# Cross attention on one core: sixteen squares-moving transfers of a group shared between SyncE's and ScalarE's queues

**Trace summary.** The page is one execution under the profiler, slowest core; times in us unless marked ns, Lnnn a source line. Parts: engine busy times, 40 slices in busy tenths (PEclk is TensorE's granted clock), DMA queues, the critical chain, the costliest instruction groups (busy, mean ns, idle before and its releaser), DMA issues.

```text
span 666.2 us, 10507 instructions
## 1 busy us (share of the span) xinstructions
PE 564.4 (85%) x3380; PEld 511.1 (77%) x3380; DVE 434.9 (65%) x477; ACT 363.9 (55%) x643; POOL 412.3 (62%) x204
## 2 busy tenths in 40 slices
PE   8677879789986998979987998979896989779665
PEld 7566779688876888878877887868786978679565
DVE  4646777568684777568684875768684877458303
ACT  3426566457664557357664566447664657347312
POOL 5006457677666758576666756775766768477643
PEclk9867999979997999889998998989999999779777
DMA  6174655875568655776568654777659654764551
GB/s 174 31 154 109 156 143 119 188 179 139 132 137 180 157 143 114 170 178 155 140 129 189 161 145 99 164 178 156 148 115 197 168 140 112 166 161 104 132 118 35
DMA packets 111326, 95.18 MB, mean 143 GB/s; under 512 B 69526, under 2 KB 90162, under 8 KB 111282
## 3 DMA queue, kind: packets, MB, share of 16 engines
q1 hardware_dynamic: 109518, 93.30, 61.1%
q10 hardware_dynamic: 1764, 1.26, 0.7%
HBM read 15.40 MB, written 0.46 MB: 24 GB/s over the span
## 4 chain that ended last, share of the span: by engine, by line
SPq 54%; PE 22%; issue 8%; DMA 7%; DVE 6%; ACT 1%; POOL 1%; ACTq 0%; DVEq 0%
SPq L316 50%; DMA wt_lo<-turned 6%; PE misc L505 5%; DVE turned L734 3%; PE scores L430 3%; PE scores L431 2%; PE scores L432 2%; PE pv L518 2%; PE pv L520 2%; PE pv L519 2%; SPq L297 2%; SPq L288 2%; DVE neg_max L716 2%; DMA ctx_in<-in_ctx_dram 1%; DVE attended L769 1%
## 5 line engine op out<-in xcount | busy, mean ns | idle before, releaser
L362 POOL TENSOR_TENSOR wt_lo<-wt_lo,wt_hi 128x1024 fp32r<-128x1024 f32 (+2 forms) x144 | 354.1, 2486 | 227.4 <-ACT wt_hi L670 227.4
L734 DVE STREAM_TRANSPOSE turned<-weights 128x1536 f32<-128x1536 f32 (+1 forms) x104 | 184.0, 1770 | 103.3 <-DMA wt_lo<-turned 85.6
L716 DVE TENSOR_REDUCE neg_max<-scores 128x1 f32<-128x1446 f32 x104 | 172.3, 1657 | 75.4 <-PE scores L432 74.7
L670 ACT ACTIVATE wt_hi<-wt_lo 128x1024 fp32r<-128x1024 f32 (+2 forms) x144 | 146.6, 1084 | 100.5 <-DMA wt_lo<-turned 100.5
L518 PE MATMUL pv<-wt_hi,ctx_hi 128*128 128x256 f32 (+2 forms) x552 | 173.1, 314 | 27.7 <-POOL wt_lo L362 19.9
L520 PE MATMUL pv<-wt_lo,ctx_hi 128*128 128x256 f32 (+2 forms) x552 | 164.6, 298 | 0.0
L519 PE MATMUL pv<-wt_hi,ctx_lo 128*128 128x256 f32 (+2 forms) x552 | 164.4, 298 | 0.0
L629 ACT ACTIVATE weights<-scores,neg_max 128x964 f32<-128x964 f32 x104 | 110.2, 1060 | 73.8 <-DVE neg_max L716 73.8
L518 PEld LDWEIGHTS pv<-wt_hi,ctx_hi 128*128 128x128 f32 x552 | 108.1, 196 | 40.7 <-POOL wt_lo L362 20.7
L430 PE MATMUL scores<-ctxT_hi,q_hi 128*128 128x482 f32 x312 | 123.8, 397 | 5.2 <-ACT weights L629 2.8
L431 PE MATMUL scores<-ctxT_lo,q_hi 128*128 128x482 f32 x312 | 122.3, 392 | 0.0
(11 more groups left out here) (92 smaller groups left out, 377.4 us busy)
## 6 DMA issues: line engine op xcount, KB each, us to landing
wt_lo<-turned SPq DMA_DIRECT2D x576, 96.0 KB, 2.4
wt_lo<-turned SPq DMA_DIRECT2D x128, 144.0 KB, 3.7
recip_rows<-recip_line SPq DMA_DIRECT2D x40, 128.0 KB, 3.6
ctx_in<-in_ctx_dram SPq DMA_DIRECT2D x7, 704.0 KB
wt_lo<-turned SPq DMA_DIRECT2D x64, 48.0 KB, 2.1
recip_rows<-recip_line SPq DMA_DIRECT2D x8, 192.0 KB, 5.3
ctx_in<-in_ctx_dram ACTq DMA_DIRECT2D x1, 704.0 KB
recip_line<-recip SPq DMA_DIRECT2D x40, 1.0 KB, 4.4
```

Source lines behind the costliest of these rows:

```text
L362: pool.tensor_tensor(low, low.bitcast(F32), piece_of(wt_hi[g % 2], g, piece).bitcast(F32), ALU.subtract).then_inc(wt_lo_done, 1)
L670: act.activation(piece_of(wt_hi[g % 2], g, piece), piece_of(wt_lo[g % 3], g, piece).bitcast(F32), ACT.Copy).then_inc(wt_hi_done, 1)
L716: dve.tensor_reduce(neg_max[:, t:t + 1], src[:, :, 0:CW], AX.XY, ALU.max, negate=True)\
L734: dve.transpose(target, source).then_inc(squares_turned, 1)
```

**Starting point.**

| what | value |
|---|---|
| time, median of three runs | 667.95 us (662.29 to 677.08) |
| the profiled execution's own time | 668.01 us |
| its span | 666.2 us |
| TensorE busy | 564.4 us (85%) |
| VectorE busy | 434.9 us (65%) |
| GpSimd busy | 412.3 us (62%) |
| ScalarE busy | 363.9 us (55%) |
| transfers' packets on queue q1, share of 16 DMA engines | 61.1% |
| mean granted TensorE clock | 0.928 of full speed |

**Computes.**

```python
qh = (q @ W_qs).reshape(B, Lq, N_HEAD, K_DIM)
kh = (k @ W_ks).reshape(B, k.shape[1], N_HEAD, K_DIM)
vh = (v @ W_vs).reshape(B, v.shape[1], N_HEAD, V_DIM)
attn = jnp.einsum('bqhd,bkhd->bhqk', qh, kh) / temperature
attn = jax.nn.softmax(attn, axis=-1)
out = jnp.einsum('bhqk,bkhd->bqhd', attn, vh).reshape(B, Lq, N_HEAD * V_DIM)
x = out @ fc_w + fc_b + residual
mu = jnp.mean(x, axis=-1, keepdims=True)
var = jnp.mean(jnp.square(x - mu), axis=-1, keepdims=True)
return (x - mu) * jax.lax.rsqrt(var + LN_EPS) * ln_g + ln_b
```

**Modification.** SyncE issues the first 12 of a group's 16 squares-moving transfers and ScalarE the last four, behind the exponentials of the tile that follows the group. The order of the 16 is rotated: in the first four every source quadrant and every target quadrant comes once. The store of a group's reciprocals, which stood ahead of the 16, now stands behind SyncE's first four. Data, sizes and the buffers are the same.

```diff
--- before.py
+++ after.py
@@ -36,6 +36,10 @@
 PROJ_STEP = 6
 SIDE = {2: ("q", 0), 5: ("q", 1), PROJ_STEP: ("proj", 0), 8: ("ctxT", 0), 9: ("ctxT", 1), 10: ("ctxT", 2),
         11: ("q", 2), 12: ("q", 3)}
+
+
+MOVES = [(q, (q + turn) % QUADS) for turn in range(QUADS) for q in range(QUADS)]
+SP_MOVES = 12
 
 
 PV_BANK, MISC_BANK = 6, 7
@@ -267,6 +271,17 @@
             eng.dma_start(ctx_in[:, 0:FULL, :],
                           ctx[b, 0:P * FULL, :].rearrange("(c p) d -> p c d", p=P)).then_inc(ctx_loaded, 16)
 
+        def move_square(eng, g, q, k):
+
+            width = SQ * quad_tiles(g, q)
+            if even(g):
+                target = by_quadrant(wt_lo[g % 3], g)[SQ * k:SQ * k + SQ, q, :, :]
+            else:
+                at = quad_start(g, q)
+                target = by_block(wt_lo[g % 3], g)[SQ * k:SQ * k + SQ, :, at:at + width]
+            eng.dma_start(target.bitcast(F32), turned_view(g)[SQ * q:SQ * q + SQ, k, :, 0:width])\
+               .then_inc(moved[g % 3], 16)
+
         @block.sync
         def _(sp):
             half = B // 2
@@ -304,21 +319,13 @@
                 elif not first:
                     sp.wait_ge(pv_done, b * (PIECES * NG) + PIECES * (g - 2))
                 sp.wait_ge(squares_turned, turned_count)
-                source = turned_view(g)
-                for k in range(QUADS):
-                    for q in range(QUADS):
-                        width = SQ * quad_tiles(g, q)
-                        if even(g):
-                            target = by_quadrant(wt_lo[g % 3], g)[SQ * k:SQ * k + SQ, q, :, :]
-                        else:
-                            at = quad_start(g, q)
-                            target = by_block(wt_lo[g % 3], g)[SQ * k:SQ * k + SQ, :, at:at + width]
-                        sp.dma_start(target.bitcast(F32), source[SQ * q:SQ * q + SQ, k, :, 0:width])\
-                          .then_inc(moved[g % 3], 16)
+                for n, (q, k) in enumerate(MOVES[:SP_MOVES]):
+                    if n == QUADS:
+                        store_reciprocals(b, g)
+                    move_square(sp, g, q, k)
 
             def body(b, par, first, last):
                 for g in range(NG):
-                    store_reciprocals(b, g)
                     move_squares(b, g, first)
                     spread_reciprocals(b, g, first)
                     if g == 1 and not last:
@@ -660,6 +667,15 @@
                 act.activation(squared[:, :], y[:, :], ACT.Square, bias=neg_mean[:, 0:1], accum_out=squares[:, :])\
                    .then_inc(squares_ready, 1)
 
+            def move_squares(b, g, first):
+                act.wait_ge(squares_turned, n_tile(b, GROUPS[g].stop - 1))
+                if g >= 3:
+                    act.wait_ge(pv_done, n_piece(b, g - 3, PIECES - 1))
+                elif not first:
+                    act.wait_ge(pv_done, b * (PIECES * NG) + PIECES * (g - 2))
+                for q, k in MOVES[SP_MOVES:]:
+                    move_square(act, g, q, k)
+
             def high_half(b, g, first):
                 act.wait_ge(moved[g % 3], n_moved(b, g))
                 if g >= 2:
@@ -682,6 +698,10 @@
                     elif t == 0:
                         act.wait_ge(filler_set, 5)
                     exponentials(score_set(par, t), b, t, par)
+                    if t == 0 and not first:
+                        move_squares(b - 1, NG - 1, False)
+                    elif t in [group.stop for group in GROUPS]:
+                        move_squares(b, group_of(t - 1), first)
                     if first:
                         for e in LATE.get(t, ()):
                             start(e)
@@ -698,6 +718,7 @@
                             high_half(b - 1 if before(t, g) else b, g, first)
             batches(act, body)
 
+            move_squares(B - 1, NG - 1, False)
             high_half(B - 1, 4, False)
             high_half(B - 1, 5, False)
             act.wait_ge(var_ready, B - 1)
```

**After the run.** Change in run time: -8.3%.

The changed kernel takes 609.5 us, the median of five runs (607.3 to 614.81); the kernel before took 666.95 us (662.29 to 677.08) beside it. The ratio is 0.917, with a 95% interval from 0.9131 to 0.9209: 57 us less. The prediction was 618 us. Medians and the ranges in brackets are of all runs of a kernel and ratios of its fast runs alone, so a ratio can differ in its third digit from the quotient of two medians.

A forecast was written before the change was run, and what follows sets the result against it. SyncE's queue of issues was taken to bound the kernel; 668 us less 65 us saved there (3.7 groups x 2.2 us x 8 sequences) plus 15 us taken back for ScalarE and TensorE gave 618 us, range 590 to 650.

The forecast's parts named there:

- What bounds the kernel: SyncE's queue bounds the kernel: issuing transfers takes 54% of the chain of waits, about 360 of 666.2 us.
- The sum, 65 us saved and 15 given back: Whole kernel: 668 us less 65 from SyncE's queue plus 15 for ScalarE's delays and TensorE's limit, giving 618 us.
- the forecast's two terms: 65 us saved on SyncE's queue; 15 us taken back for ScalarE's four issues and TensorE nearing its limit.
- The 2.2: Gain in us of a group on the chain, rather than 2.7, since sixteen transfers can't land in much under 8.5 us.
- The limit on which parts of a sequence could gain: Only the 45 us per sequence on SyncE's queue, 3.7 groups of 12.2 us, can gain: at most 80 us in all.
- elsewhere on the chain: Part of each sequence's chain of waits outside SyncE's issuing of transfers, put at only 33 us.
- ScalarE's 364 and 128 us: ScalarE's 364 us busy plus 128 us for the four issues per group, put at 74% of the new span.
- The price of the order and the store: Rotated order of the squares' transfers and later store of the reciprocals on SyncE, priced at nothing.
- The way to a slower kernel: ScalarE's four issues delay the next exponentials 2.7 us per group: about 730 us if all 48 count; slower by over 2%, chance 0.06.

**Why the prediction came out as it did.**

The forecast was 618 us in a range of 590 to 650; 609.5 was measured, 57 us under the kernel before.

**The main cause.** The kernel before was bound by SyncE's queue, which issued all sixteen transfers of each group. From the first square's issue to the last one's end it was occupied for 601 of 615 us, 12.5 us for each of 48 groups, and waited for others only 14 us. Moving four of the sixteen issues to ScalarE cut that to 499 us occupied, let 59 us of waits in, and so made this stretch 57 us shorter. The split of the issues alone took 603.8 us; the rotated order and the later store without it took 671.5 us, no gain. Waits that are met already, ahead of SyncE's issues, made its queue long again with no transfer added and squares on both queues: with 15 ahead of each issue it was occupied for 702 us and the kernel took 766.0, with 25 for 874 us and 931.6. Waits of ScalarE and VectorE for landed squares fell from 186 us to 38 with the change and rose to 467 in the slowest of these. TensorE's mean granted clock rose from 0.928 to 0.957 with the change; a queue occupied for all but 14 us leaves that little to explain.

**What bounds the kernel: right.** The step was that SyncE's issues, 54% of the chain of waits, set the pace. They are 4% of it now, and SyncE waits for VectorE instead (24.9 us at the read back of the reciprocals, 16.1 ahead of squares). The Trainium skill ("DMA: Bandwidth & Descriptors", the section on issuing engines not being separate DMA queues) says that starting DMAs on several engines only saves sequencer time in starting them, as all run on the same 16 DMA engines. This case agrees: the packets' time was 412 us before and 399 after, and a transfer's median time to landing rose from 2.6 to 3.2 us. The same section of the Trainium skill also calls that time usually small relative to the DMA itself. Here it wasn't: an issue came every 0.64 us, while the packets of a transfer held the 16 engines for at most 0.53 us (407 us of queue q1 over 768 transfers of squares).

**The sum, 65 us saved and 15 given back: 7 us short, and partly by luck.** The forecast took 2.7 us off SyncE's queue in each group, 128 us in all, let 2.2 us of each of 3.7 groups per sequence reach the end, and took 15 us back for ScalarE and TensorE. The net was 50 us, against 57 measured. The queue lost 102 us and not 128, because what stayed on it held it for longer: a square's issue a mean of 0.67 us instead of 0.64, the reciprocals' store 0.68 instead of 0.40. Of the 102 us 45 came back as waits of SyncE; the runs don't tell how far for ScalarE's issues and how far for another limit, so they don't split the forecast's two terms. ScalarE's issues held its queue for 131 us, as forecast (128). The 2.2 rested on the claim that sixteen squares can't land in much under 8.5 us because of the DMA engines. No run tests that bound, and its 0.53 us for a transfer is an upper one: it counts all of queue q1's 93.3 MB, of which the squares are 79. The limit on which parts of a sequence could gain (45 of 83 us) came from one chain, and a chain names one path: SyncE was occupied for 601 of 615 us, not for 54% of the time. These two errors pull opposite ways, too much taken off the queue and too little of the time allowed to gain, and that the net came near is in part luck. Two figures beside the sum were off: elsewhere on the chain lay 38 us of a sequence, not 33, and ScalarE's 364 and 128 us are 80% of 618, not 74%. Neither enters the sum.

**The price of the order and the store, put at nothing: wrong in part.** The order is free: with the old order and everything else of the change, 609.0 us. The store behind the first four is not, it seems: with split alone, stored ahead, 603.8 us, about 5 us less and with no overlap between the runs, though the two ratios to the kernel before (0.915 and 0.904) have intervals that overlap a little. Where SyncE was still the limit, order and store together made no measurable difference (ratio 1.006, 0.9997 to 1.0123), and that is all that the rows before could have told. The store's issues held SyncE for 33 us behind the first four squares and for 20 ahead of them; whether that is the price wasn't tested.

**The way to a slower kernel, 730 us if four issues on ScalarE delay every group: didn't happen at four, began at eight.** With eight issues on ScalarE the kernel took 660.3 us, 51 more than with four, though hardly anyone waited for squares any more (5.3 and 0.2 us). ScalarE's issues held its queue for 287 us (131 with four), and its wt_hi copies stood behind them for 64 us. Transposes waited 57.0 us for exponentials (19.9 with four) and products 67.4 us for wt_lo (23.6). SyncE's queue was not the limit: from first square to last it waited 231 of 605 us, of the whole span 75.0 us (0.9 with four) for its own store of the reciprocals to land; how much of the 51 us that part makes wasn't separated.

**What to carry to other kernels.**

When the chain of waits runs through one queue's issues and that queue hardly waits for anyone, count issues times their spacing per stage: here that sum was the time of the stage, 601 of 615 us, though the packets of both queues took only 412. Look at the queue's own waits as well as the chain, which gave it 54% only. Move only as many issues as bring that sum under the next limit, because the engine that takes them runs its own list in order; here four of sixteen gave 57 us and eight gave 6. Expect less off the queue than the issues' number says: 102 us here, where four issues of 0.67 us for each of 48 groups would be 128. Small tokens on the limiting queue (a store, a read back, a wait that is met) count as well.

**What the runs showed of the hardware.**

- A tiny transfer cost as much to issue as a large one: in the kernel with five tiny transfers more per group, 32 values of 4 bytes held SyncE for a median of 582 ns and squares of 48 to 144 KB for 590.
- A wait that is met already isn't free on SyncE's queue. The counts of instructions (11,713, 14,593 and 17,473 against 10,558) give 2, 7 and 12 more per issue for 5, 15 and 25 waits written. By the medians issues came 0.64 us apart with none, 0.69 with 2, 0.98 with 7 and 1.29 with 12, so beyond two one costs 0.06 us. The first two cost under 0.03 each; the issue behind them shrank from 595 to 507 ns.
- Issues can hold a queue for about 4 us where the usual is 0.59: up to 3.6 us for one transfer of squares in the kernel before, where 29 of 768 held it for over 1 us, and up to 4.1 in the kernel with the tiny transfers. What holds them wasn't found.
